# Attention and expert block on one core: the beginning of the first two batches put in another order

## The diff under test

- The rotation's second half is no longer computed by VectorE from two half-height pieces of the projections: TensorE multiplies by weights with the two halves of columns swapped (a new input `swapped_w`), and VectorE multiplies that by the sine table and -1 in one instruction.
- On VectorE, batch 0's rotation and split come right after its weight; routing follows them, and batch 1's rotation and the expert weights stand between the two groups of row maxima. The sums of batch 0's weight wait for the step before the last one instead of the last one.
- GpSimd stops in the weight of batch 1 until batch 0's split is done.
- SyncE waits until batch 0's stack has landed before it issues the shared and the expert loads; x is loaded in two halves, the second on ScalarE's queue.
- TensorE projects batch 1 between its second and third score tile; some `keep_warm` counts and banks change.
- ScalarE issues the K stack ahead of other work, and the high parts of the shared and of the first expert are made before the softmax.

```diff
@@ -152,11 +153,13 @@
+        SWAPPED = (bank[2], bank[6])
...
@@ -225,7 +229,7 @@
 
         def qk_bank(b):
 
-            return bank[1] if b == AHEAD else bank[0]
+            return {1: bank[4], AHEAD: bank[1]}.get(b, bank[0])
 
         def nmax_bank(b):
             return bank_bf[7] if b == 0 else bank_bf[3]
@@ -296,7 +300,7 @@
         @block.sync
         def _(sp):
             for name, dst, src in (("y", y_sb[:], cond), ("cw", cw_sb[:, 0:4], cw[:, 0:4]),
-                                   ("x", xT_sb[:], xT), ("aw", aw[:], attn_w),
+                                   ("x", xT_sb[:, 0:2 * S], xT[:, 0:2 * S]), ("aw", aw[:], attn_w),
                                    ("ident", ident[:], identity), ("mask", mask_sb[:], masks)):
                 sp.dma_start(dst, src).then_inc(ld[name], 16)
 
@@ -321,6 +325,7 @@
                 sp.dma_start(out[b], res[:]).then_inc(stored, 16)
 
             stack(0)
+            sp.wait_ge(stacked[0], 16 * DMAS)
             sp.dma_start(shared_sb[:], shared).then_inc(ld["shared"], 16)
             sp.wait_ge(topi_ready, 1)
             load_expert(0, 0)
@@ -346,6 +351,8 @@
             w = wtmp
             step(nc.gpsimd.tensor_tensor(w[:], cw_sb[:], ys, ALU.mult))
             step(nc.gpsimd.tensor_tensor(w[:, 0:4], w[:, 0:4], w[:, 4:8], ALU.add))
+            if b == 1:
+                nc.gpsimd.wait_ge(parts_ready, 3)
             step(nc.gpsimd.tensor_tensor(w[:, 0:2], w[:, 0:2], w[:, 2:4], ALU.add))
             step(nc.gpsimd.tensor_tensor(w[:, 0], w[:, 0], w[:, 1], ALU.add))
             at_least(nc.gpsimd, cond_done, b)
@@ -469,28 +476,33 @@
                 gate_hi(b, k)
                 up_hi(k)
 
+            nc.scalar.dma_start(cw_sb[:, 4:8], cw[:, 4:8]).then_inc(cw_late, 16)
             for name, dst, src in (("cmask", cmask_sb[:], cmask), ("cbias", cbias_sb[:], cbias),
-                                   ("rope", rope_sb[:], rope)):
-                if name == "cmask":
-                    nc.scalar.dma_start(cw_sb[:, 4:8], cw[:, 4:8]).then_inc(cw_late, 16)
+                                   ("sw", sw[:], swapped_w), ("rope", rope_sb[:], rope)):
                 nc.scalar.dma_start(dst, src).then_inc(ld[name], 16)
+            nc.scalar.dma_start(xT_sb[:, 2 * S:B * S], xT[:, 2 * S:B * S]).then_inc(x_late, 16)
             act.wait_ge(ones_ready, 1)
             one = ones[:, 0:1].to_broadcast([128, H * S // 2])
-            for slot in (1, 2):
-                nc.scalar.activation(slot_words(qst, slot), one, ACT.Copy, scale=0.0).then_inc(blank[slot], 1)
-                nc.scalar.activation(slot_words(kst, slot), one, ACT.Copy, scale=ONES_BF).then_inc(blank[slot], 1)
-                if slot == 1:
-                    hidden(0)
-                    act.wait_ge(gap_ready, 1)
-                    nc.scalar.activation(gexp[:], gap[:], ACT.Exp).then_inc(gexp_ready, 1)
-                    values(0)
-                    hidden(1)
-                    act.wait_ge(blank[0], 2)
-                    for part in range(3):
-                        act.wait_ge(parts_ready, part + 1)
-                        stack_rows(nc.scalar, 0, 1, part)
-                        if part == 0:
-                            values(1)
+
+            def fill_slot(tile, slot, value):
+                nc.scalar.activation(slot_words(tile, slot), one, ACT.Copy, scale=value).then_inc(blank[slot], 1)
+
+            fill_slot(qst, 1, 0.0)
+            fill_slot(kst, 1, ONES_BF)
+            hidden(0)
+            values(0)
+            act.wait_ge(blank[0], 2)
+            for part in range(3):
+                act.wait_ge(parts_ready, part + 1)
+                stack_rows(nc.scalar, 0, 1, part)
+            hidden(1)
+            fill_slot(qst, 2, 0.0)
+            values(1)
+            fill_slot(kst, 2, ONES_BF)
+            act.wait_ge(gap_ready, 1)
+            nc.scalar.activation(gexp[:], gap[:], ACT.Exp).then_inc(gexp_ready, 1)
+            act.wait_ge(ld["shared"], 16)
+            nc.scalar.activation(w_hi[:, TOPK], shared_sb[:, 0:2 * I], ACT.Copy).then_inc(w_hi_ready, 1)
             for b in range(B):
                 if b > 0:
                     for u in range(UNITS - HELD):
@@ -501,6 +513,8 @@
                 if b > 0:
                     gelu(b - 1, UNITS - HELD)
                 maxima(b, 0)
+                if b == 0:
+                    expert_hi(0, 0)
                 if ahead:
                     values(b + AHEAD)
                 if b > 0:
@@ -516,11 +530,6 @@
                     softmax(b, h)
                     if b == 0 and h == 0:
                         maxima(0, 1)
-                    if b == 0 and h == 3:
-                        act.wait_ge(ld["shared"], 16)
-                        nc.scalar.activation(w_hi[:, TOPK], shared_sb[:, 0:2 * I], ACT.Copy).then_inc(w_hi_ready, 1)
-                    if b == 0 and h == 6:
-                        expert_hi(0, 0)
                 expert_hi(b, 1)
             for u in range(UNITS):
                 gelu(B - 1, u)
@@ -548,13 +557,17 @@
             def first_conditioned_weight():
 
                 w = wfirst
-                nc.vector.tensor_scalar(w[:, 0], cw_sb[:, 0], y_sb[:, 0:1], None, ALU.mult)
-                link(nc.vector.tensor_scalar(w[:, 1], cw_sb[:, 1], y_sb[:, 1:2], None, ALU.mult))
+                for g in range(2):
+                    nc.vector.tensor_scalar(w[:, g], cw_sb[:, g], y_sb[:, g:g + 1], None, ALU.mult)\
+                        .then_inc(dve_step, 1)
                 for g in range(2, G):
                     if g == 4:
                         dve.wait_ge(cw_late, 16)
-                    link(nc.vector.scalar_tensor_tensor(w[:, g % 2], cw_sb[:, g], y_sb[:, g:g + 1], w[:, g % 2],
-                                                        ALU.mult, ALU.add))
+                    dve.wait_ge(dve_step, g - 1)
+                    nc.vector.scalar_tensor_tensor(w[:, g % 2], cw_sb[:, g], y_sb[:, g:g + 1], w[:, g % 2],
+                                                   ALU.mult, ALU.add).then_inc(dve_step, 1)
+                n[0] = G
+                dve.wait_ge(dve_step, G)
                 link(nc.vector.tensor_tensor(w[:, 0], w[:, 0], w[:, 1], ALU.add))
                 dve.wait_ge(ld["cmask"], 16)
                 nc.vector.tensor_tensor(wbT[:], w[:, 0], cmask_sb[:], ALU.mult).then_inc(wb_ready, 1)
@@ -599,6 +612,13 @@
                                                   rope_sb[at:at + 64, 1].unsqueeze(1).to_broadcast([64, 2, S]),
                                                   ALU.mult)
                 ins.then_inc(roped_ready, 1)
+
+            def rotary_swapped(b):
+
+                dve.wait_ge(swapped_done, b + 1)
+                nc.vector.scalar_tensor_tensor(roped[:, b % 2, 1], SWAPPED[b][:].rearrange("p (q t) -> p q t", q=2),
+                                               -1.0, rope_sb[:, 1].unsqueeze(1).to_broadcast([128, 2, S]),
+                                               ALU.mult, ALU.mult).then_inc(roped_ready, 1)
 
             def product(b, u):
                 m = UNITS * b + u
@@ -701,21 +721,22 @@
             dve.wait_ge(ld["y"], 16)
             dve.wait_ge(ld["cw"], 16)
             first_conditioned_weight()
-            routing()
             nc.vector.memset(slot_words(kst, 0), ONES_BF).then_inc(blank[0], 1)
+            rotary_cos(0)
+            rotary_swapped(0)
+            dve.wait_ge(roped_ready, 1)
+            split(nc.vector, 0, link)
             dve.wait_ge(ld["ident"], 16)
             nc.vector.tensor_copy(ident_bf[:], ident[:]).then_inc(identbf_ready, 1)
-            expert_weights()
-            rotary_cos(0)
-            rotary_sin(0)
-            dve.wait_ge(roped_ready, 1)
-            split(nc.vector, 0, link)
-            rotary_cos(1)
-            rotary_sin(1)
+            routing()
             for g in range(len(groups(0))):
                 for f in range(FILLS // 2 * g, FILLS // 2 * (g + 1)):
                     row_max(0, f)
                 split_maxima(0, g)
+                if g == 0:
+                    rotary_cos(1)
+                    rotary_swapped(1)
+                    expert_weights()
             for b in range(B + 1):
                 if b > 0:
                     if b < B:
@@ -764,6 +785,8 @@
         def _(pe):
             def condition(b):
                 pe.wait_ge(ld["x"], 16)
+                if b >= 2:
+                    pe.wait_ge(x_late, 16)
                 pe.wait_ge(wb_ready, b + 1)
                 at_least(pe, val_ready, b)
                 at_least(pe, oT_ready, b - AHEAD)
@@ -778,10 +801,14 @@
                     pe.wait_ge(fill_read, FILLS - 3)
                 elif b > AHEAD:
                     pe.wait_ge(fill_read, FILLS * (b - AHEAD + 1))
-                at_least(pe, roped_ready, b if b < AHEAD else 0)
                 for q in range(2):
                     ins = pe.matmul(qk_bank(b)[:, q * S:(q + 1) * S], aw[:, q, :], hT[:], start=True, stop=True)
```

(44 more changed lines are left out.)

## The computation

```python
w_bot = einsum('bg,got->bot', y, weight * mask)         # one weight per batch
h = einsum('bnt,bot->bno', x, w_bot) + bias
Q, K, V = (split_heads(h @ W) for W in (Wq, Wk, Wv))
Q, K = rope(Q), rope(K)          # x * cos + rotate_half(x) * sin
scores = where(causal, Q @ K.T / sqrt(8), -inf)
x = x + (softmax(scores) @ V) @ Wo
rw = softmax(cond_8);  w, sel = top_k(rw, 2);  w = w / w.sum()
out = sum(w[k] * mlp(x, expert[sel[k]]) for k in (0, 1)) + mlp(x, shared)
x = x + quantized_linear(out, weight, bias)
```

## Baseline

| what | before |
|---|---|
| median of 3 runs | 186.56 us (185.48 to 188.56) |
| the profiled execution: its time, its span | 184.93 us, 183.0 us |
| busy PE, DVE, ACT, POOL | 153.4, 120.3, 78.6, 62.5 us |
| granted TensorE clock, 0 to 8.4 us | 1.00 |
| granted TensorE clock, 8.4 to 19.5 us | 0.57 |
| granted TensorE clock, 19.5 to 31.07 us | 0.79 |
| DMA share and rate, 19.5 to 31.07 us | 0.71, 213 GB/s |

### Its profile

One profiled execution on the slowest core, in us unless ns is written; L12 is line 12 of the kernel. 1 busy time (PEld: TensorE's weight loads), 2 busy tenths in 40 slices (PEclk: granted clock), 3 DMA queues, 4 the chain that ended last, 5 costly groups with the idle time before them and its releaser, 6 DMA issues.

```text
span 183.0 us, 3632 instructions
## 1 busy us (share of the span) xinstructions
PE 153.4 (84%) x1331; PEld 125.2 (68%) x1331; DVE 120.3 (66%) x308; ACT 78.6 (43%) x158; POOL 62.5 (34%) x51
## 2 busy tenths in 40 slices
PE   7665912995899899995999999899999999789951
PEld 7655901884475798973657998676699866579940
DVE  3899930989347986568568972666897266444363
ACT  4621052014964223592561236876123687623300
POOL 8299656000698991097050002205000230500000
PEclk9955795899999999997899999999999999999997
DMA  5700279620000334403310045000004400000000
GB/s 167 257 10 0 58 232 325 212 67 5 4 2 0 73 94 180 178 3 79 94 35 0 0 170 182 3 5 29 0 4 172 177 5 5 24 4 0 0 0 29
DMA packets 10864, 13.18 MB, mean 72 GB/s; under 512 B 1055, under 2 KB 8927, under 8 KB 10847
## 3 DMA queue, kind: packets, MB, share of 16 engines
q1 hardware_dynamic: 9248, 11.88, 20.3%
q10 hardware_dynamic: 1599, 1.08, 1.9%
HBM read 9.19 MB, written 0.52 MB: 53 GB/s over the span
## 4 chain that ended last, share of the span: by engine, by line
PE 58%; DVE 20%; DMA 12%; ACT 4%; ACTq 3%; issue 2%; SPq 0%; DVEq 0%
PE bank L814 16%; PE bank L850 11%; PE bank L918 6%; DMA qst<-nmT 6%; PE bank L902 4%; PE bank L873 4%; DMA kst<-parts 4%; PE bank L870 4%; PE bank L903 3%; DVE nmax L619 2%; ACTq L283 2%; DMA cw_sb<-in_cw 2%; PE bank L931 2%; PE bank L803 2%; PE bank L905 2%
## 5 line engine op out<-in xcount | busy, mean ns | idle before, releaser
L393 POOL TENSOR_TENSOR w_lo<-expert,w_hi 128x1024 fp32r<-128x1024 f32 x8 | 18.9, 2358 | 70.7 <-ACT w_hi L466 70.5
L441 ACT ACTIVATE gact<-bank 128x256 f32<-128x256 f32 x48 | 18.4, 383 | 48.9 <-PE bank L814 47.4
L619 DVE TENSOR_REDUCE nmax<-bank 128x2 f32<-128x512 f32 (+1 forms) x48 | 31.7, 683 | 8.5 <-PE bank L873 8.5
L456 ACT ACTIVATE probs<-bank 128x384 f32<-128x384 f32 x64 | 27.7, 499 | 12.2 <-PE bank L905 11.2
L814 PE MATMUL bank<-x_hi,w_hi 128*128 128x256 f32 x96 | 31.1, 326 | 1.8 <-ACT gact L441 1.1
L814 PE MATMUL bank<-x_lo,w_hi 128*128 128x256 f32 x96 | 26.6, 283 | 0.6 <-DVE x_lo L662 0.4
L814 PE MATMUL bank<-x_hi,w_lo 128*128 128x256 f32 x96 | 26.7, 279 | 0.0
L870 PE MATMUL bank<-mask_sb,ident_bf 128*128 128x256 bf16 (+1 forms) x48 | 15.5, 324 | 8.4 <-DMA kst<-parts 7.6
L902 PE MATMUL bank<-mask_sb,ident_bf 128*128 128x256 bf16 x64 | 18.2, 284 | 3.5 <-ACT probs L456 2.2
L610 DVE SCALAR_TENSOR_TENSOR act_<-bank,gate_w,gact 128x256 f32<-128x256 f32 x32 | 15.4, 483 | 8.3 <-ACT gact L441 8.1
L814 PEld LDWEIGHTS bank<-x_hi,w_hi 128*128 128x128 f32 x96 | 18.1, 189 | 4.1 <-ACT gact L441 1.7
(11 more groups left out here) (123 smaller groups left out, 258.9 us busy)
## 6 DMA issues: line engine op xcount, KB each, us to landing
expert<-in_experts SPq DMA_DIRECT2D x8, 768.0 KB, 4.5
qst<-parts SPq DMA_DIRECT2D x24, 64.0 KB
kst<-parts SPq DMA_DIRECT2D x18, 64.0 KB
shared_sb<-in_shared SPq DMA_DIRECT2D x1, 768.0 KB, 6.2
xT_sb<-in_xT SPq DMA_DIRECT2D x1, 512.0 KB, 6.6
out<-res SPq DMA_DIRECT2D x4, 128.0 KB, 1.8
kst<-parts ACTq DMA_DIRECT2D x6, 64.0 KB
cw_sb<-in_cw ACTq DMA_DIRECT2D x1, 256.0 KB, 3.1
```

Source lines behind the costliest of these rows:

```text
L393: nc.gpsimd.tensor_tensor(w_lo[:, k], w[:, 0:2 * I], w_hi[:, k].bitcast(F32), ALU.subtract)\
L441: nc.scalar.activation(gact[:, u % 2], GATE[:, 0:S], ACT.Gelu_apprx_tanh).then_inc(gelu_ready, 1)
L456: nc.scalar.activation(probs[:, h % PSLOTS], ST_BANK[h % 3][:, 0:384], ACT.Exp, scale=ISQ).then_inc(exp_ready, 1)
L619: nc.vector.tensor_reduce(nmax[:, t, first:first + heads], S_BANK[f % 4][:].rearrange("p (h k) -> p h k", h=heads), AX.X, ALU.max, negate= ...
```

## A guess before measuring

Until about 31 us one chain ending in batch 0's stack was taken to bound the kernel; -2.9, -0.7, -2.0 and -4.5 there, then +4 and -1.6, net about -7.8, gave 178.8 us, range 175.0 to 183.0.

## Timing with the edit

The kernel now needs 2.9% less time.

The changed kernel is faster: the ratio to the kernel before is 0.9708, 95% interval 0.9647 to 0.977. With the median of before, 186.68 us in these runs, that is about 181.2 us (186.68 x 0.9708). The median of all four of its executions is 182.88 us; two of them, 183.98 and 185.62 us, ran in a slower state of the chip, and the ratio leaves them out. The profiled execution took 180.67 us with a span of 178.9 us, against 184.93 and 183.0 before, so these two differ by 4.3 us where the ratio gives about 5.5.

The account below looks back on a forecast made before the run.

Parts of the forecast that it names:

- The first tile at about 21 us: TensorE's first score tile, after batch 0's stack lands: claimed to start at about 21 us, 10 us earlier.
- The rotation starts earlier: Batch 0's rotation on VectorE: claimed to start no longer behind routing and the expert weights, about -2.9 us.
- The sine half from swapped projections: Rotation's sine half: 1.39 us in two half-height pieces, priced as the full-height cosine piece of 0.69, -0.7 us.
- A faster split: Batch 0's split: add and first cast fall to about 0.7 and 0.5 us once GpSimd waits; in all -2.0.
- Nothing beside the last stack transfer: Batch 0's last stack transfer: 6.85 us falls to 2 to 2.5 with the loads behind it, -4.5 us.
- Batch 1's work between the tiles: Batch 1's projections between second and third score tile, its rotation and expert weights between row maxima groups: +4 us.
- The softmax relieved of the high splits: ScalarE's softmax: shared split of 0.94 us and an expert's split leave it for earlier idle time, -1.6 us.
- The strongest way to be slower: Batch 1's late rotation delays GpSimd's split, second stack and low weight parts; TensorE waits in expert stage: 190 us; slower 0.04.

## Looking back

### Why the prediction came out right on the whole, and which step failed

The prediction was 178.8 us in a range of 175.0 to 183.0, faster; measured were about 181.2 us by the ratio. The direction and the mechanism of the gain were right; the gain was forecast at 7.8 us (its terms add up to 7.7) and measured at about 5.5 (186.68 - 181.2), because one cost was not in the sum. That the miss is no larger is in part luck: another term was over-sized, and a higher TensorE clock, which the prediction did not have, helped.

**Main cause.** The stack of batch 0 lands earlier: the first score tile starts at 21.28 us instead of 31.04. Part of that gain is then given back because GpSimd now works while VectorE is on the critical path. With GpSimd's low weight split and all its work behind that held until VectorE had quantized the output weight, and nothing else changed, the ratio to the kernel before fell from 0.9708 to 0.9548, and the first expert unit started at 50.91 us instead of 56.09 (4.7 of these 5.2 us lie behind the first score).

**The first tile at about 21 us: right, at 21.28.** Its terms, as the traces show them:

- The rotation starts earlier because routing and expert weights no longer stand before it: forecast -2.9, measured 14.53 to 10.86, -3.7. The part beyond the forecast is the two projections, which take 1.10 us instead of 1.89, with the granted clock at 1.00 between 8.4 and 19.5 us, where it was 0.57 before. The weight's sums finish sooner, at 7.58 us instead of 8.27, but that gained next to nothing: TensorE's product with x waits for x in both kernels and starts at 8.29 us instead of 8.42.
- The sine half from swapped projections: forecast -0.7, measured 1.39 to 0.69 us, -0.7.
- A faster split: forecast -2.0, measured 5.86 to 3.53 us, -2.3; but only its add and first cast lie on the chain, 2.84 to 1.18 us, -1.7, as the issuing of the K transfers behind them takes 4.64 us in both kernels. Without GpSimd's wait in the weight of batch 1 the split took 7.0 us, so this part hangs on the wait. At the first tile the wait is worth less, 1.05 us; at the first score it is 2.7, as TensorE then idles longer ahead of the tiles and its clock falls.
- Nothing beside the last stack transfer: forecast -4.5, from an estimate of 2 to 2.5 us that names no row, measured 6.85 to 2.87 us, -4.0. Without the wait that holds the loads it took 6.08 us, the first tile came 3.2 us later and the span was 184.7 us in the profiled execution and 182.2 in the fastest. With that wait alone, put into the kernel before, the ratio was 0.9892: 3.1 us won at the first tile, 1.4 left at the first score, as batch 1's stack, queued behind the later loads, was then moving beside the transfer of the maxima, which took 3.34 us instead of 2.03.

**Batch 1's work between the tiles, forecast at +4: over-sized.** From first tile to first score it took 13.8 us instead of 11.5, +2.3. The projections cost less than priced: both pairs together hold the chain 0.92 + 0.86 us, at a granted clock of 1.00, where the sum took 1.89 for one pair. The tiles gain too: the kernel before had a granted clock of 0.65 between 31 and 35 us, in the first tiles after an idle stretch of 7.6 us. One piece of this stretch was not foreseen: the last product of the expert weights took 1.14 us, beside GpSimd's sum from 29.83 to 31.09 us, and the row maxima waited behind it.

**The softmax relieved of the high splits, forecast at -1.6: this step failed.** The forecast was that ScalarE's softmax, rid of the splits of expert weights into high parts, would end sooner. The stretch from first score to first expert unit did not shrink by 1.6 us, it grew from 17.0 to 21.0. The high splits did leave it. But the same move made the low splits start on GpSimd at 35.67 us, right when VectorE splits the second group of maxima and quantizes the output weight; before, GpSimd had stood idle until ScalarE's high split at 46 us released it. Behind the low splits GpSimd goes on to the next batch's weight, which meets the quantization. Six VectorE instructions took 6.81 us instead of 1.40. The sum had put this cost at nothing. With the low split and GpSimd's later work held back the stretch took 16.3 us, 0.7 less than before: about half of the forecast gain was there, under a loss of 4.7.

The prediction had named the blocking where the change avoids it (the add and the first cast of batch 0) and not where the change creates it. The Trainium skill, page "SBUF — State Buffer", section "Who interferes with whom", says that VectorE instructions in a two-port mode, or with two inputs in SBUF against a GpSimd instruction that reads SBUF, contend with GpSimd for a shared port pair, and that whichever starts second waits for the whole instruction of the other. This trace agrees: a subtraction of 0.18 us that began 0.19 us behind GpSimd's ended with it, 2.19 us later, while row maxima that read PSUM ran at 0.61 to 0.69 us beside GpSimd's split.

**The strongest way to be slower** was that GpSimd's work for batch 1 comes too late for TensorE. It did not happen in the changed kernel: TensorE had no wait for a low part from 34 us to the end. It appeared, at 1.2 us, when GpSimd's low split and what follows it were held back by 4 us.

What stays open: the swapped projections were not undone alone. Their 0.7 us is read from the two traces, and what they cost TensorE (0.88 and 0.86 us on the chain) from the trace after. Nor was VectorE's new order or the longer `keep_warm` undone alone, so the 3.7 us of the earlier rotation and the higher clock in it are read from the traces too.

### What to carry to other kernels

When a stage is pulled forward, list what its engine-mates do in the new interval: an engine that stood idle because it was fed late is fed earlier too, and on GpSimd that can stop VectorE exactly where VectorE has become critical. Price a VectorE step between SBUF tiles by what GpSimd runs at that time, not by its row of before. Holding back a bulk load is worth what it frees, but look at what stands behind it in its queue: that comes later too, and can meet a small transfer that others wait for.

### What the runs showed of the hardware

- A VectorE subtraction of 128x16 elements took 0.18 us alone and 2.19 us when it began 0.19 us behind a GpSimd instruction of 2.35 us; GpSimd's instruction was not lengthened (2.36 before).
- With both engines on long chains, both slow down. Without GpSimd's wait during batch 0's split, GpSimd's first sum of the next weight took 1.60 us instead of 1.27 while VectorE's split went from 3.5 to 7.0 us.
- One-element instructions (0.15 and 0.16 us at 40.65 and 40.84) and copies out of PSUM (0.41 us) were not lengthened beside GpSimd.
- TensorE idle for 2.0 us ahead of the first tiles kept a granted clock of 1.00; with the loads not held behind the stack it was idle for 5.4 us, and the clock stood at 0.50, its lower level, between 21.5 and 26.5 us; one batch's two projections then took 2.02 us instead of 1.08. An idle stretch of 4.3 us, in the run without GpSimd's wait, left it at 0.74 from 21.5 to 24 us and 0.58 to 26.5 us.
